# A decoder layer on eight cores: logits and their maximum in one VectorE operation, x in two halves, new orders

**Trace summary.** The page is one execution under the profiler, slowest core; times in us unless marked ns, Lnnn a source line. Parts: engine busy times, 40 slices in busy tenths (PEclk is TensorE's granted clock), DMA queues, the critical chain, the costliest instruction groups (busy, mean ns, idle before and its releaser), DMA issues.

```text
span 41.0 us, 1097 instructions; the slowest of 8 cores (40.2 to 41.0 us)
## 1 busy us (share of the span) xinstructions
PE 33.6 (82%) x415; PEld 27.4 (67%) x415; DVE 27.4 (67%) x71; ACT 22.9 (56%) x64; POOL 18.1 (44%) x40
## 2 busy tenths in 40 slices
PE   0999956999999959749999799999989999993000
PEld 0999745999964658547468568787948997991000
DVE  1828645489599999999959999992445425238300
ACT  0393537278576397936284969183759983470000
POOL 2500056147997997985397904920000050050500
PEclk9999999999999999999999999999999999999999
DMA  0197797998200000000000000000000000000201
GB/s 0 38 178 44 174 310 221 319 274 324 98 0 0 16 0 0 0 0 0 8 0 24 0 0 0 0 0 0 0 0 16 0 0 0 0 0 0 64 8 55
DMA packets 2021, 2.23 MB, mean 54 GB/s; under 512 B 224, under 2 KB 1504, under 8 KB 2016
## 3 DMA queue, kind: packets, MB, share of 16 engines
q1 hardware_dynamic: 1728, 1.97, 18.1%
q10 hardware_dynamic: 288, 0.20, 2.4%
HBM read 2.03 MB, written 0.13 MB: 53 GB/s over the span
## 4 chain that ended last, share of the span: by engine, by line
PE 52%; DVE 17%; DMA 13%; issue 5%; ACT 3%; POOL 2%; POOLq 1%; ACTq 1%
PE s_bank L584 23%; DMA mix_sb<-in_mix 13%; PE t_bank L584 9%; PE v_bank L584 9%; PE t_bank L631 8%; DVE logits L363 3%; DVE neg_top L369 3%; DVE shifted L373 3%; DVE z L323 3%; DVE stats L313 2%; ACT probs L511 1%; POOLq L39 1%; PE s_bank L662 1%; DVE mv L315 1%; POOL rstd L265 1%
## 5 line engine op out<-in xcount | busy, mean ns | idle before, releaser
L511 ACT ACTIVATE probs<-t_bank 128x512 f32<-128x512 f32 x8 | 4.8, 599 | 3.7 <-PE t_bank L631 3.6
L363 DVE SCALAR_TENSOR_TENSOR logits<-s_bank,rstd,bias 128x512 f32<-128x512 f32 x8 | 5.9, 743 | 0.5 <-PE s_bank L584 0.4
L265 POOL TENSOR_TENSOR rstd<-ln_var,neg_half 128x1 f32<-128x1 f32 x3 | 1.7, 552 | 10.0 <-DVE ln_var L319 10.0
L631 PE MATMUL t_bank<-ident,shifted 128*128 128x128 f32 x32 | 4.9, 281 | 0.9 <-DVE shifted L373 0.8
L369 DVE TENSOR_REDUCE neg_top<-logits 128x4 f32<-128x512 f32 x8 | 5.3, 679 | 0.1
L584 PE MATMUL t_bank<-ones 128*128 128x128 f32 x18 | 4.2, 385 | 1.1 <-DVE ones L304 1.1
L631 PEld LDWEIGHTS t_bank<-ident,shifted 128*128 128x128 f32 x32 | 3.5, 141 | 1.9 <-issue 1.8
L270 POOL TENSOR_TENSOR shifted<-logits,neg_top 128x512 f32<-128x512 f32 x3 | 3.5, 1165 | 2.9 <-DVE neg_top L369 2.9
L584 PEld LDWEIGHTS t_bank<-ones 128*128 128x128 f32 x18 | 3.8, 302 | 1.1 <-DVE ones L304 1.1
L584 PE MATMUL v_bank<-probs,v_pad 128*32 128x128 f32 x64 | 3.4, 282 | 0.2 <-ACT probs L511 0.2
L459 ACT ACT_TABLE_LOAD x2 | 2.6, 1283 | 1.7 <-PEq L881 1.7
(11 more groups left out here) (121 smaller groups left out, 79.4 us busy)
## 6 DMA issues: line engine op xcount, KB each, us to landing
wexp_sb<-in_w_exp SPq DMA_DIRECT2D x1, 258.0 KB, 5.3
resw_sb<-in_res_w SPq DMA_DIRECT2D x1, 256.0 KB, 5.4
ctx_sb<-in_ctx SPq DMA_DIRECT2D x1, 256.0 KB, 5.5
wcon_sb<-in_w_con SPq DMA_DIRECT2D x1, 256.0 KB, 5.5
bias_rows<-in_out_bias SPq DMA_DIRECT2D x1, 192.0 KB, 5.1
up_fac<-in_up_factors SPq DMA_DIRECT2D x1, 184.0 KB, 5.9
down_fac<-in_down_factors SPq DMA_DIRECT2D x1, 184.0 KB, 5.3
mix_sb<-in_mix ACTq DMA_DIRECT2D x1, 128.0 KB, 5.2
```

The costliest lines, as they stand in the source:

```text
L265: nc.gpsimd.tensor_tensor(rstd[:, k, b:b + 1], ln_var[:, k, b:b + 1], neg_half[:], ALU.pow).then_inc(rstd_ok[k][b], 1)
L363: nc.vector.scalar_tensor_tensor(logits[:, n], quads(score_ps[n]), rstd[:, 1, b:b + 1], bias[:].rearrange("p (j t) -> p j t", j=1).to_broa ...
L511: nc.scalar.activation(probs[:, n], quads(t_bank[:, n % 2, :]), ACT.Exp).then_inc(exp_ok, 1)
L631: ins = nc.tensor.transpose(t_bank[:, n % 2, j * T:(j + 1) * T], shifted[:, n, j, :], ident[:])
```

**Starting point.**

| | before |
|---|---|
| median of 3 runs | 43.05 us (42.9 to 43.29) |
| the profiled execution, its own time | 42.85 us |
| its span, slowest core | 41.0 us (cores 40.2 to 41.0) |
| granted TensorE clock, by core | 0.978 to 1.000 |
| busy: PE, DVE, ACT, POOL | 33.6, 27.4, 22.9, 18.1 us |
| chain that ended last | PE 52%, DVE 17%, DMA 13%, issue 5% of the span |

**Task.**

```python
def layer(x, ctx, mask):                     # all float32; 16 sequences of 128 x 128
    h = layernorm(x) * g + b;  last = shift_by_one_row(h)
    k, v, r = [(h * m + last * (1 - m)) @ W.T for m, W in ...]
    den = scan(den * exp(td) + exp(k));  num = scan(num * exp(td) + exp(k) * v)
    x = layernorm(x + (sigmoid(r) * num / (den + 1e-8)) @ Wo.T)         # z1
    q, key, value = x @ Wq, ctx @ Wk, ctx @ Wv   # 16 heads of 8
    logits = q @ key.T / sqrt(8) + (1 - mask) * -1e9
    x = layernorm(x + softmax(logits) @ value @ Wo2 + bo)               # z2
    hidden = gelu(butterfly(x @ W_exp + b_exp, up) + up_bias)
    return layernorm(x + butterfly(hidden, down) @ W_con + b_con + down_bias)
```

**Modification.**

- Sequence 0 of x comes as two half transfers on the queues of SP and ScalarE. Sequence 1 of x goes third on SP's queue, `res_w` moves from there to third on ScalarE's.
- The query weights are negated, so the scores are too. `tensor_tensor_reduce` on each of the four heads adds a mask term divided by the row's scale, multiplies by the scale, and keeps the minimum, which is the negated maximum. GpSimd makes the mask term (`scaled_bias`) from the deviation that ScalarE computes in one more operation. The subtraction is turned round accordingly.
- GpSimd adds the output bias to z1 (`with_bias`), and TensorE adds both by one product instead of two.
- The orders on all engines change. VectorE scales the V weights before the first scan input and handles x of sequence 1 after it. TensorE transposes x after the projections of sequence 0. Keys of sequence 1 are masked before those of sequence 0. The R projection of sequence 1 becomes the last work before the first scores, and the second four scores come after the turns of tiles 1 and 2 and ahead of the values of tile 1, not behind them. In the tail, the product that ends `down_m` is split in two halves around the attention output of sequence 1. ScalarE and GpSimd follow similarly.
- Warm-up products on TensorE: four instead of two before the first turn, and one of half the columns after it instead of two.

```diff
         @block.sync
         def _(sp):
-            sp.dma_start(x_sb[:, 0, :], x[0]).then_inc(x_in[0], 16)
-            sp.dma_start(mix_sb[:, 0:MIX_K], mix[:, 0:MIX_K]).then_inc(mixk_in, 16)
-            sp.dma_start(resw_sb[:], res_w).then_inc(resw_in, 16)
+            sp.dma_start(x_sb[0:H, 0, :], x[0, 0:H]).then_inc(x_in[0], 16)
+            sp.dma_start(mix_sb[:, 0:KEYS], mix[:, 0:KEYS]).then_inc(mixk_in, 16)
+            sp.dma_start(x_sb[:, 1, :], x[1]).then_inc(x_in[1], 16)
...
+            def scaled_bias(b):
+                pool.wait_ge(bias_ok, 1)
+                pool.wait_ge(sd_ok[b], 1)
+                nc.gpsimd.tensor_scalar(bias_sd[:, b, :], bias[:], sd[:, b:b + 1], 0.0, ALU.mult,
+                                        ALU.add).then_inc(biassd_ok[b], 1)
+
+            def with_bias(b):
+                pool.wait_ge(z1_ok[b], 1)
+                nc.gpsimd.tensor_tensor(z1_bo[:, b, :], z1[:, b, :], bias_rows[:, 0, :], ALU.add).then_inc(z1bo_ok[b], 1)
...
-            def biased(n):
+            def masked_top(n):
                 b = n // NR
                 dve.wait_ge(s_ok, n + 1)
-                nc.vector.scalar_tensor_tensor(logits[:, n], quads(score_ps[n]), rstd[:, 1, b:b + 1],
-                                               bias[:].rearrange("p (j t) -> p j t", j=1).to_broadcast([P, HQ, T]),
-                                               ALU.mult, ALU.add).then_inc(logit_ok, 1)
-
-            def top(n):
-                dve.wait_ge(logit_ok, n + 1)
-                nc.vector.tensor_reduce(neg_top[:, n, :], logits[:, n], AXIS.X, ALU.max, negate=True).then_inc(top_ok, 1)
+                dve.wait_ge(biassd_ok[b], 1)
+                for j in range(HQ):
+                    ins = nc.vector.tensor_tensor_reduce(logits[:, n, j, :], quads(score_ps[n])[:, j, :], bias_sd[:, b, :],
+                                                         rstd[:, 1, b:b + 1], 3.0e38, ALU.add, ALU.min,
+                                                         neg_top[:, n, j:j + 1])
+                ins.then_inc(top_ok, 1)
 
             def shift(n):
                 dve.wait_ge(top_ok, n + 1)
-                nc.vector.tensor_tensor(shifted[:, n], logits[:, n],
+                nc.vector.tensor_tensor(shifted[:, n],
                                         neg_top[:, n, :].rearrange("p (j o) -> p j o", o=1).to_broadcast([P, HQ, T]),
-                                        ALU.add).then_inc(shift_ok["D"], 1)
+                                        logits[:, n], ALU.subtract).then_inc(shift_ok["D"], 1)
...
-            for b in range(B):
-                dve.wait_ge(x_in[b], 16)
-                moments(0, b, x_sb[:, b, :])
+            dve.wait_ge(x_in[0], 2 * 16)
+            moments(0, 0, x_sb[:, 0, :])
             normed(z0, x_sb[:, 0, :], 0, 0, z0_ok)
-            normed(z0, x_sb[:, 1, :], 0, 1, z0_ok)
-            scan_input(0)
+            dve.wait_ge(mixk_in, 16)
             dve.wait_ge(mixrv_in, 16)
             nc.vector.tensor_scalar(w_cur[:, W_V, :], mixw[:, W_V, :], col[:, C_MIX + W_V:C_MIX + W_V + 1], None,
                                     ALU.mult).then_inc(wcurv_ok, 1)
-            scan_input(1)
+            scan_input(0)
+            dve.wait_ge(x_in[1], 16)
+            moments(0, 1, x_sb[:, 1, :])
             dve.wait_ge(decay_ok, 1)
             scan_den(0)
+            normed(z0, x_sb[:, 1, :], 0, 1, z0_ok)
             weighted(0)
             denominator(0)
             scan_num(0)
-            masked_keys(0)
+            scan_input(1)
+            masked_keys(1)
             dve.wait_ge(num_ok[0], 1)
             dve.wait_ge(inv_ok[0], 1)
             nc.vector.tensor_tensor(gated[:, 0, :], num[:, 0, :], inv[:, 0, :], ALU.mult).then_inc(gated_ok[0], 1)
-            masked_keys(1)
+            masked_keys(0)
             dve.wait_ge(y_ok[0], 1)
             moments(1, 0, y_ps[0])
             scan_den(1)
             weighted(1)
+            scan_num(1)
+            normed(z1, y_ps[0], 1, 0, z1_ok)
             denominator(1)
-            scan_num(1)
-            dve.wait_ge(bias_ok, 1)
-            dve.wait_ge(rstd_ok[1][0], 1)
-            biased(0)
-            top(0)
-            normed(z1, y_ps[0], 1, 0, z1_ok)
-            biased(1)
-            top(1)
+            masked_top(0)
+            masked_top(1)
             dve.wait_ge(y_ok[1], 1)
             moments(1, 1, y_ps[1])
+            masked_top(2)
             shift(1)
-            biased(2)
+            masked_top(3)
             normed(z1, y_ps[1], 1, 1, z1_ok)
-            biased(3)
-            top(2)
-            top(3)
-            dve.wait_ge(rstd_ok[1][1], 1)
-            biased(4)
-            top(4)
-            biased(5)
-            biased(6)
-            top(5)
-            top(6)
+            masked_top(4)
+            masked_top(5)
+            masked_top(6)
             shift(5)
-            biased(7)
-            top(7)
+            masked_top(7)
             heads(0)
...
             normed(z2, x2_ps[0], 2, 0, z2_ok)
+            heads(1)
             dve.wait_ge(z2p_ok[0], 1)
             nc.vector.tensor_copy(z2_t[:, 0, :], z2t_ps[0]).then_inc(z2t_ok[0], 1)
-            heads(1)
             dve.wait_ge(x2_ok[1], 1)
...
-            act.dma_start(x_sb[:, 1, :], x[1]).then_inc(x_in[1], 16)
-            act.dma_start(mix_sb[:, MIX_K:], mix[:, MIX_K:]).then_inc(mixrv_in, 16)
+            act.dma_start(x_sb[H:P, 0, :], x[0, H:P]).then_inc(x_in[0], 16)
+            act.dma_start(mix_sb[:, KEYS:], mix[:, KEYS:]).then_inc(mixrv_in, 16)
+            act.dma_start(resw_sb[:], res_w).then_inc(resw_in, 16)
...
+                if k == 1:
+                    nc.scalar.activation(sd[:, b:b + 1], ln_var[:, k, b:b + 1], ACT.Exp, scale=0.5).then_inc(sd_ok[b], 1)
...
             def attended_of_z1(b):
-                mm(x2_ps[b], ident[:], bias_rows[:, 0, :], True, False)
-                mm(x2_ps[b], ident[:], z1[:, b, :], False, False)
+                pe.wait_ge(z1bo_ok[b], 1)
+                mm(x2_ps[b], ident[:], z1_bo[:, b, :], True, False)
...
+            def down_final(blocks):
+                for f in blocks:
+                    for g in range(FB):
+                        ins = mm(down_ps[32 * g:32 * g + 32, f * C:(f + 1) * C], down_low[:, g, f, :], down_mid[:, g, :],
+                                 f == 0, True)
+                    if f == FB - 1:
+                        ins.then_inc(downm_ok, 1)
...
-                pe.wait_ge(x_in[b], 16)
-                ins = nc.tensor.transpose(xt_ps[:, b * T:(b + 1) * T], x_sb[:, b, :], ident[:])
-            ins.then_inc(xt_ok, 1)
-            keep_clock(2, t_bank[:, 1, 3 * P:4 * P])
+            keep_clock(4, t_bank[:, 1, 3 * P:4 * P])
             first_turn(0)
-            keep_clock(1, t_bank[:, 1, 3 * P:4 * P])
-            first_turn(1)
-            keep_clock(1, t_bank[:, 1, 3 * P:4 * P])
+            keep_clock(1, t_bank[:, 1, 3 * P:3 * P + 64])
             pe.wait_ge(pad_ok, 1)
             pe.wait_ge(xn_ok[0], 1)
             project(0, W_K, k_ps[0], k_ok[0])
             project(0, W_R, r_ps[0], r_ok[0])
             project(0, W_V, v_ps[0], v_ok[0])
+            for b in range(B):
+                pe.wait_ge(x_in[b], 2 * 16 if b == 0 else 16)
+                ins = nc.tensor.transpose(xt_ps[:, b * T:(b + 1) * T], x_sb[:, b, :], ident[:])
+            ins.then_inc(xt_ok, 1)
             pe.wait_ge(resw_in, 16)
             pe.wait_ge(center_ok, 1)
             mm(cwq_ps, center[:], resw_sb[:, WQ, :], True, True).then_inc(cwq_ok, 1)
+            first_turn(1)
             pe.wait_ge(ctx_in, 16)
             mm(kc_ps, ctx_sb[:, 2, :], ctx_sb[:, 0:2, :].rearrange("p b t -> p (b t)"), True, True).then_inc(kc_ok, 1)
-            pe.wait_ge(xn_ok[1], 1)
-            pe.wait_ge(ek_ok[0], 1)
-            project(1, W_K, k_ps[1], k_ok[1])
-            pe.wait_ge(cwq_sb, 1)
-            mm(wocq_ps, resw_sb[:, WO, :], q_w[:, 0, :], True, True).then_inc(wocq_ok, 1)
             pe.wait_ge(xt_sb, 1)
             mm(vc_ps[:, 0:C], ctx_sb[:, 0, :], ctx_sb[:, 3, :], True, True)
             mm(vc_ps[:, C:2 * C], ctx_sb[:, 1, :], ctx_sb[:, 3, :], True, True).then_inc(vc_ok, 1)
+            pe.wait_ge(cwq_sb, 1)
+            mm(wocq_ps, resw_sb[:, WO, :], q_w[:, 0, :], True, True).then_inc(wocq_ok, 1)
+            pe.wait_ge(xn_ok[1], 1)
+            residual_of_x(0)
+            pe.wait_ge(ek_ok[0], 1)
+            project(1, W_K, k_ps[1], k_ok[1])
             pe.wait_ge(ekv_ok[0], 1)
             queries_of_x(0)
-            residual_of_x(0)
-            pe.wait_ge(er_ok[0], 1)
-            project(1, W_R, r_ps[1], r_ok[1])
             pe.wait_ge(gated_ok[0], 1)
             residual(0)
             pe.wait_ge(wocq_sb, 1)
             queries(0)
...
             values(6)
+            attended_of_z1(1)
             values(7)
-            second_turn(0)
             pe.wait_ge(dense_ok[3], 1)
             pe.wait_ge(downmid_sb, 1)
-            for f in range(FB):
```

(103 more changed lines are left out.)

1 line of the change is left out of this document (removed).

**Outcome.** The edit cost 3.7% of the run time.

| | before | after |
|---|---|---|
| median | 43.17 us (42.90 to 44.32, 4 runs) | 44.66 us (44.43 to 44.91, 4 runs) |
| ratio | | 1.0368, 95% interval 1.0275 to 1.046 |
| the profiled execution, its own time | 42.85 us | 44.73 us |
| its span, slowest core | 41.0 us (cores 40.2 to 41.0) | 42.7 us (cores 41.5 to 42.7) |

The change makes the kernel slower by 3.7%. The forecast was 42.3 us. In the experiments the kernel before was itself disturbed in part (medians of 43.52 us beside the first four and 44.92 beside the last four), so the experiments are judged by the stretches of their profiles, core by core, and their times stand beside.

What follows compares the result with a forecast made beforehand. It took VectorE to bound the kernel from 13 us on. From 43.05 us it subtracted 0.4 (logits), 0.3 and 0.1 (tail), with the front even, for 42.25; it predicted 42.3 us, range 41.4 to 44.0.

Steps and rivals of the forecast that it cites:

- The fused operation: VectorE's eight tiles of logits: 1.1 to 1.3 us a tile instead of 1.25 to 1.4; 0.8 us saved, 0.4 counted.
- The front is even: Ahead of the first tile: weights for R and V landing 0.3 us sooner, given back by back-to-back projections of sequence 0.
- the second z1: Behind the fourth tile: the second half of the scores still waits for it, so only 0.4 of 0.8 us counts.
- The tail: Around 30.8 to 32.9 us: half of 32 small matmuls moved behind sequence 1's attention output, 0.3 us; earlier last sum, 0.1.
- The prediction's strongest way to a slower kernel: VectorE's tiles: minimum's accumulator read only after draining, 0.40 us a piece, 1.6 a tile, 44.6 us; slower overall given 0.22.

**Why the prediction was wrong.**

It forecast 42.3 us, range 41.4 to 44.0, and the kernel took 44.66. The main cause is GpSimd: the mask term and the receptance of sequence 1, which the first tile of logits needs, now stood behind more work in its queue and came late, and the first tile started 1.6 us later in the mean (14.40 us instead of 12.81). The fused operation, its main argument, did what it was trusted with; the loss came ahead of it, where the forecast had called the change even.

- **"The front is even", gains and losses of 0.3 us each: this step failed.** The first tile of logits started at 12.60 to 13.01 us before and at 13.77 to 14.99 after; on the slowest cores that is +1.99 us, more than the whole growth of the span. The forecast looked at the weights' landing and at the three projections, and never followed the operands of the first tile and of the one VectorE operation ahead of it. These are the receptance of sequence 1 (the exponential of its R projection, to which GpSimd adds one) and the mask term, which is new work for GpSimd. On GpSimd, whose new order the diff above does not print, the change put three more growth steps and the mask ahead of both: the receptance came 4.14 us after the first use of the up factors instead of 2.63, on the slowest cores. It also made the R projection of sequence 1 the last on TensorE and its exponential late on ScalarE. VectorE idled 1.74 us for the receptance on the slowest core, and on seven of the eight cores the first tile started 0.14 to 0.16 us behind the mask term. With everything ahead of the first tile put back, and the rest of the change kept, the first tile started at 12.41 to 13.18 us.
- **The late receptance and mask term, tested.** With GpSimd's order and the place of the R projection and its exponential put back, and nothing else, the first tile came at 13.41 us in the mean instead of 14.40 (12.81 before), and the kernel took 43.55 us instead of 44.66. The measure that late inputs do not blur is the stretch from the first statistics of y (the sum whose layer norm is z1) to the first tile. It was 1.83 us before and 3.18 in the mean after; with GpSimd's order alone put back it was 2.78, since GpSimd then waited for the exponential, and with the R projection and its exponential early too 1.97. So the two together, undone, give back 1.21 of the 1.35 us. With GpSimd's order alone the first tile itself was no earlier (14.46), as y came 0.45 us later in that profile. The R projection alone was not tried.
- **The other 0.6 us of the front** (13.41 against 12.81) is mostly a later y: 0.47 us, and 0.14 in the stretch behind it. A part is the first scan input behind the V weights: with that alone put ahead of them again y came at 10.95 instead of 11.23 us in the mean (10.98 before), and the first tile at 14.06. Inputs landed later too: the up factors were first used at 8.40 to 9.05 us before and at 8.80 to 10.05 after, although GpSimd then no longer waits for a product of VectorE (`den_r`) ahead of them. In the changed kernel SP spends 0.54 us on issuing half of x, and 0.38 on the whole of it before; the up factors' issue starts at 2.94 instead of 2.64 us. Sending res_w by its old queue did not make them land sooner (9.00 to 9.71), so what else delays them stays open. The half transfers of x and the warm-up products were put back only together with the whole front, so their shares are not known.
- **The fused operation: the mechanism was right, its size underestimated.** Forecast were 1.1 to 1.3 us a tile and 0.8 us of VectorE saved in all. It takes 1.08 a tile, and VectorE's busy time fell by 1.8 us (27.4 to 25.6), twice as much. With the pair of operations in its place in the changed kernel VectorE is busy for 27.3 us, and the stretch from the first tile to the last normalisation is 1.0 us longer.
- **But little of it showed against the kernel before**: from the first tile to the last normalisation 25.68 us became 25.35 on the slowest cores, 0.33 less, and 0.20 less in the mean of all cores. The forecast counted on 0.4 us by the fused form and 0.4 more by the tail. The time saved on the first four tiles turned into a wait. Before, VectorE still had two maxima to take while TensorE made the scores of sequence 1, and idled 0.44 us ahead of tile 4; now all of its work is done when they start, and it idles 1.49. Two things end that wait together, the mask term of sequence 1 (22.57 us) and the scores (22.55); tile 4 starts at 22.71. With that mask term alone put ahead of GpSimd's subtraction of tile 2 it was ready 2.6 us earlier, counted from the first tile, but the wait was still 1.62: the subtraction ended 0.27 us later, and the scores, which now stand behind the turn of tile 2 and so behind that subtraction, started 0.28 later. No run put the scores back. The forecast's reason, that they wait for the second z1, is close: z1 ended at 21.23 us, and they started behind the turn at 21.41.
- **The tail, forecast at 0.4 us less, took 0.29 more**: from the first statistics of x2 to the last normalisation 9.80 us before, 10.09 after. Splitting the product that ends `down_m` was to free the attention output of sequence 1. That output now waits for VectorE's product with the inverse sums, which starts at 33.00 us, 2.75 behind those statistics instead of 2.19. By the timeline this is because TensorE's product that adds z1 with the bias now stands between the last two tiles' values, where it takes 0.42 us. One more product there, in the run with the bias added by TensorE again, cost another 0.22 us. The product was not moved alone.
- **The prediction's strongest way to a slower kernel, 44.6 us, met the time by accident.** It rested on a fused piece of 0.40 us; a piece takes 0.27.

**What to carry to other kernels.**

When an order changes, list for the first operation of the bottleneck engine every operand and the queue it now stands in, on the helper engines above all: an engine at 45% busy can hold 30% of the chain. Undoing one of two waits that end close together shows only a part (0.40 of 1.21 us ahead of the first tile) or nothing (ahead of tile 4), so look at what the engine waits for next before calling a cause refuted. And compare stretches on all cores: from the first tile on they agreed within 0.03 us in the changed kernel, while the start of that tile, which followed the landing of the up factors by way of GpSimd, differed by 1.2.

**What the runs showed of the hardware.**

**A scan of VectorE beside a large GpSimd instruction.** On core 7 of the changed kernel:

```profile
12.11 1.10 POOL L252 TENSOR_TENSOR up_low<-low_a,mix_sb 128x512 f32<-128x512 f32 x1
12.13 1.35 DVE L376 TENSOR_TENSOR_SCAN num<-decay_row,ekv 128x128 f32<-128x128 f32 x1
```

The scan takes 0.42 us where GpSimd has no such work. On the five cores of the changed kernel where a scan started beside GpSimd's dense low factor, it took 0.97 to 1.35 us and ended 0.27 or 0.28 us behind GpSimd's instruction. In the kernel before, and in the runs with GpSimd's order ahead of the first tile put back, the low factor was over or within 0.25 us of its end when these scans began, and they took at most 0.53 us. So an order on GpSimd can also lengthen what VectorE does beside it.

**TensorE at half rate.** TensorE's products ahead of the first tile ran at half rate on some cores. In the run with the mask term of sequence 1 moved, core 7 (stretches: us, busy time of TensorE with its instructions, granted clock, DMA share, GB/s) shows it:

```profile
6.00:7.00 1.00, 0.03 (x1) 1.00 1.00 279
7.00:8.00 1.00, 1.00 (x7) 0.74 0.92 292
8.00:9.00 1.00, 1.00 (x7) 0.50 1.14 300
9.00:10.00 1.00, 1.00 (x6) 0.50 0.88 270
```

TensorE was idle for 1.12 us until 6.97. The granted clock then fell to 0.50, the lower of its two levels (1.2 GHz against 2.4), and was back at 1.00 from 11 us on, after work without a pause. A projection of four passes took 0.85 us there instead of 0.44, and the first tile started at 15.28 us, the latest of its run, whose mean was 14.31. The Trainium skill, page "TensorE: Matmul & The Clock Gate", Part 1, has it that "the default state is throttled, and activity releases the throttle"; this core agrees in that the clock fell after an idle stretch and rose again under steady work.

The other such cores differ from this one. With the pair of operations put back, core 6 took 0.43 us from one pair of passes to the next instead of 0.22, after 1.79 us of idle, but its transpose ahead of that idle stretch, at 5.11 us, was slow already (0.42 us, 0.33 on cores at full rate). Its record shows a granted clock of 1.00 throughout, so durations are the surer sign. Nor does the length of the idle stretch tell which core it will be: with res_w back in its old queue a core had it after 0.23 us of idle, and with the pair put back another kept full rate after 1.52. What decides it stays open. In the changed kernel's own profile one core had it, for its first projection, and likewise with the first scan input put ahead of the V weights.
